# Graph layer and routed experts on one core: weight sums reduced for two chunks at once, ScalarE's comparisons moved ahead, x loaded behind the first blank tile

**Trace summary.** The page is one execution under the profiler, slowest core; times in us unless marked ns, Lnnn a source line. Parts: engine busy times, 40 slices in busy tenths (PEclk is TensorE's granted clock), DMA queues, the critical chain, the costliest instruction groups (busy, mean ns, idle before and its releaser), DMA issues. The chain is left out here.

```text
span 1576.5 us, 19481 instructions
## 1 busy us (share of the span) xinstructions
PE 1147.7 (73%) x6444; PEld 978.1 (62%) x6444; DVE 707.4 (45%) x2025; ACT 387.5 (25%) x879; POOL 582.3 (37%) x625
## 2 busy tenths in 40 slices
PE   3333534354353218999999989999999947999986
PEld 2222323343232117888888878888888837999985
DVE  8443533212121101344444442777777773545446
ACT  2132522312241000111111121111111112334346
POOL 5676666566666664000000000111111124555544
PEclk9999999656655558999999998999999967999998
DMA  7995000210000003333333204544444473222227
GB/s 245 379 394 212 1 1 1 78 48 1 1 1 1 0 5 126 125 126 125 126 126 126 84 0 156 198 161 159 172 146 159 161 239 111 72 72 72 71 62 244
DMA packets 79728, 180.76 MB, mean 115 GB/s; under 512 B 28994, under 2 KB 58316, under 8 KB 73228
## 3 DMA queue, kind: packets, MB, share of 16 engines
q1 hardware_dynamic: 48360, 151.67, 27.0%
q0 software_dynamic: 19776, 15.76, 3.8%
q10 hardware_dynamic: 11492, 12.07, 2.4%
HBM read 122.12 MB, written 57.33 MB: 114 GB/s over the span
## 5 line engine op out<-in xcount | busy, mean ns | idle before, releaser
L474 POOL DMA_INDIRECT weights_by_cell<-w_cell,cell x391 | 387.2, 990 | 218.9 <-issue 184.8
L1238 PE MATMUL ps<-w 128*128 128x256 f32 x1300 | 301.1, 385 | 1.1 <-ACT w L904 1.1
L1238 PE MATMUL ps<-x_rows,w 128*128 128x256 f32 x1250 | 285.0, 382 | 19.1 <-DVE w_cell L662 18.6
L522 POOL DMA_INDIRECT token_and_home_of_slot<-pair,slot_id x50 | 49.8, 995 | 623.8 <-DVE slot_id L832 616.2
L1238 PEld LDWEIGHTS ps<-x_rows,w 128*128 128x128 f32 x1250 | 238.0, 192 | 53.2 <-DVE w_cell L662 20.1
L1238 PEld LDWEIGHTS ps<-w 128*128 128x128 f32 x1300 | 243.0, 191 | 33.0 <-ACT w L904 2.6
L1046 PE MATMUL ps<-key_part,pick 128*128 128x256 f16 x196 | 56.1, 383 | 148.5 <-ACT layer L921 69.1
L1074 PEld LDWEIGHTS ps<-w,layer 128*128 128x128 bf16 x784 | 55.5, 115 | 110.0 <-issue 82.9
L1046 PEld LDWEIGHTS ps<-key_part,pick 128*128 128x128 f16 x196 | 15.7, 112 | 170.8 <-ACT layer L921 73.9
L1074 PE MATMUL ps<-w,layer 128*128 128x3 bf16 x784 | 53.9, 173 | 84.6 <-issue 68.5
L656 DVE TENSOR_TENSOR layer<-ps,w 128x1024 bf16<-128x1024 f32 x70 | 84.9, 1219 | 58.7 <-remote 42.6
(11 more groups left out here) (242 smaller groups left out, 1459.6 us busy)
## 6 DMA issues: line engine op xcount, KB each, us to landing
w<-weights_by_cell SPq DMA_DIRECT2D x49, 1600.0 KB
weights_by_cell<-w SPq DMA_DIRECT2D x26, 1600.0 KB
w<-in_L_ffn_w_dram SPq DMA_DIRECT2D x32, 512.0 KB
weights_by_cell<-w_cell,cell POOLq DMA_INDIRECT x391
w<-in_x_dram ACTq DMA_DIRECT2D x1, 3072.0 KB
hot<-in_x_dram ACTq DMA_DIRECT2D x24, 128.0 KB
normalised_rows<-hot ACTq DMA_DIRECT2D x24, 128.0 KB, 5.1
out_dram<-w SPq DMA_DIRECT2D x24, 128.0 KB
```

The source lines that it names most:

```text
L474: pool.indirect_dma_start(adj[:, :], bass.IndirectOffsetOnAxis(ap=cell[0:m, c:c + 1].bitcast(U32), axis=0), w_cell[0:m, n, half * CH + j:h ...
L522: pool.indirect_dma_start(home[:, :], bass.IndirectOffsetOnAxis(ap=slot_id[0:m, k, d:d + 1].bitcast(U32), axis=0), pair[0:m, k, d, :], Non ...
L1238: mm = pe.matmul(bank(k % 2, 0, D), ring[:, place_of(k), s * P:(s + 1) * P], tab[q][:, s, :], start=(s == 0), stop=(s == NT - 1))
```

**Old kernel.**

| | us |
|---|---|
| time, median of 3 runs | 1567.94 (1566.67 to 1576.37) |
| profiled execution, its own time | 1578.13 |
| its span | 1576.5 |
| PE busy | 1147.7 (73%) |
| DVE busy | 707.4 (45%) |
| ACT busy | 387.5 (25%) |
| POOL busy | 582.3 (37%) |

**Reference program.**

```python
row, col = (edge_index[0], edge_index[1])
ew = jnp.clip(jnp.abs(_safe(edge_weight.reshape(-1))), 1e-06, None)
deg = jax.ops.segment_sum(ew, col, num_segments=N) + 1.0
dis = jax.lax.rsqrt(deg)
for W, b, g, be in ((W1, b1, ln_g1, ln_b1), (W2, b2, ln_g2, ln_b2)):
    xw = h @ W
    msg = (dis[row] * ew * dis[col])[:, None] * xw[row]
    agg = jax.ops.segment_sum(msg, col, num_segments=N) + (dis * dis)[:, None] * xw
    h = relu(layernorm(agg + b)) + h
```

**Change tried.**

- DVE takes the sums of two chunks with one reduction (one bank holds both), from chunk 2 on; `w_ready` then rises by two. Chunks 0 and 1 stay single. It does so at every fourth pair instead of every second one.
- ScalarE compares an `ACT_PAIRS` pair right behind the last one in its order of work, not at its own place in the loop.
- x is loaded once the first blank tile is stored; the second blank tile waits for x, and the mean of x is taken at pair 9 and no longer at pair 14.
- The long iotas of GpSimd are cut in pieces; `limits` waits for the first eight constants only; the `unplaced` table has room of its own, so that ScalarE's products wait for its store no more.

```diff
--- before.py
+++ after.py
@@ -47,7 +47,7 @@
 VSIZE = NT * P * P
 ARING, MRING, DRING, DG = 3, 3, 3, 8
 KBANKS, ACT_BANK = 2, 2
-CONSTS, LATE_CONSTS = 5, 14
+CONSTS, LIMIT_CONSTS, LATE_CONSTS = 5, 8, 9 + 4 + 3 + 7
 PAD_DST, MID, BIG = 3400, 1600.0, 3.0e38
 PAIRS = -(-NT // 2)
 DEG_COLS = [g * P + half * SH + c for g in range(SG) for half in range(2) for c in range(0, min(SH, SBS - g * SH), DG)]
@@ -55,7 +55,7 @@
 HOT_LAST = HOT_FIRST + (3 * len(DEG_COLS) - 1) // HOT_STEP
 LOWS = -(-NT * P // 512)
 LOW_CHUNK = 8
-P_MEAN, P_PASSED, P_SHIFT, P_DEG = 14, 14, 22, HOT_LAST + 4
+P_MEAN, P_PASSED, P_SHIFT, P_DEG = 9, 14, 22, HOT_LAST + 4
 T_APPLY, APPLY_STEP, T_TAB, TAB_STEP, T_DEG = 46, 4, 88, 2, 2 * P_DEG
 T_SCALE = max(2 * P_DEG + 6, T_TAB + TAB_STEP * NT + 2)
 T_TILE, TILE_STEP = T_SCALE + 4, 2
@@ -69,6 +69,15 @@
 
 def by_act(p):
     return p in ACT_PAIRS
+
+
+def sums_of(m):
+
+    return range(m, m + 1) if m < 2 else range(2 * m - 2, min(2 * m, CHUNKS))
+
+
+def sums_with(n):
+    return n if n < 2 else 1 + n // 2
 
 
 def part_pair(g, j):
@@ -191,7 +200,6 @@
         blank = w1[:, RSIZE:RSIZE + HALF]
         key_gap = w1[:, RSIZE + HALF:RSIZE + HALF + 4 * SBE].rearrange("p (s h q) -> p s h q", s=2, h=2)
         passed = w1[:, RSIZE + HALF + 4 * SBE:RSIZE + HALF + 4 * SBE + NT * P].bitcast(BF16).rearrange("p (c d) -> p c d", c=SC)
-        unplaced = first_rows[:, :, :].rearrange("p n d -> p (n d)")[:, 0:2 * ROWTILES].bitcast(I32).rearrange("p (r c) -> p r c", c=2)
         xin = ring[:, 1:3, :].rearrange("p a f -> p (a f)").rearrange("p (n d) -> p n d", d=D)
         raw = ring[:, 0, :]
         e_int = raw[:, 0:1024].bitcast(I32).rearrange("p (g q) -> p g q", g=SG)
@@ -232,6 +240,7 @@
         hot = sb("hot", [P, DRING, P, DG], BF16)
         hot_hi = sb("hot_hi", [P, 2, NT, DG], BF16)
         hot_w = setup(DRING * 3 * NT * DG, BF16).rearrange("p (r k n b) -> p r k n b", r=DRING, k=3, b=DG)
+        unplaced = setup(2 * ROWTILES, I32).rearrange("p (r c) -> p r c", c=2)
         layer = sb("layer", [P, 2 * D + 3 * P + 1 + 2 * 3 * P + 3 * D])
         same = layer[:, 0:(MRING + 1) * 2 * SBE].bitcast(BF16).rearrange("p (r s h q) -> p r s h q", s=2, h=2, q=SBE)
         w_cell = sb("w_cell", [P, CHUNKS, 2 * CH])
@@ -351,8 +360,9 @@
                 for t in range(VT):
                     if t >= 2:
                         sp.wait_ge(blanked[t % 2], 16 * (t // 2 + t % 2))
+                    if t == 1:
+                        sp.wait_ge(x_in, 32)
                     if t == 3:
-                        sp.wait_ge(x_in, 32)
                         for k, a in enumerate((g["gw1"], g["gw2"])):
                             sp.dma_start(wmat[:, k, :, :], a.rearrange("(k p) d -> p k d", p=P)).then_inc(small_in, 16)
                         for k, name in enumerate(("gb1", "gg1", "gn1", "gb2", "gg2", "gn2")):
@@ -450,14 +460,16 @@
                           allow_small_or_imprecise_dtypes=True).then_inc(late_consts, 1)
                 pool.iota(v_of[:, :], pattern=[[P, VT]], base=0, channel_multiplier=1,
                           allow_small_or_imprecise_dtypes=True).then_inc(late_consts, 1)
-                pool.iota(lo_ref, pattern=[[1, P], [0, DG]], base=0, channel_multiplier=0,
-                          allow_small_or_imprecise_dtypes=True).then_inc(late_consts, 1)
+                for k in range(0, P, P // 4):
+                    pool.iota(lo_ref[:, k:k + P // 4, :], pattern=[[1, P // 4], [0, DG]], base=k, channel_multiplier=0,
+                              allow_small_or_imprecise_dtypes=True).then_inc(late_consts, 1)
                 pool.iota(hi_ref[:, :, :], pattern=[[1, NT], [0, DG]], base=0, channel_multiplier=0,
                           allow_small_or_imprecise_dtypes=True).then_inc(late_consts, 1)
                 pool.iota(unplaced[:, :, 1], pattern=[[1, ROWTILES]], base=2 * REGION, channel_multiplier=ROWTILES).then_inc(late_consts, 1)
                 pool.memset(unplaced[:, :, 0], 0).then_inc(late_consts, 1)
-                pool.iota(low, pattern=[[1, NT * P + 1]], base=0, channel_multiplier=0,
-                          allow_small_or_imprecise_dtypes=True).then_inc(late_consts, 1)
+                for k in range(0, NT * P + 1, 512):
+                    pool.iota(low[:, k:min(k + 512, NT * P + 1)], pattern=[[1, min(512, NT * P + 1 - k)]], base=k, channel_multiplier=0,
+                              allow_small_or_imprecise_dtypes=True).then_inc(late_consts, 1)
 
                 regs = [pool.alloc_register(f"blank_need{k}") for k in range(4)]
 
@@ -616,7 +628,7 @@
                 dve.wait_ge(cols_ready, 1)
 
                 def limits():
-                    dve.wait_ge(late_consts, LATE_CONSTS)
+                    dve.wait_ge(late_consts, LIMIT_CONSTS)
                     dve.wait_ge(ends_in, 16 * 5)
                     did(dve.tensor_copy(end_dst[:, :, 0], ends_i[:, :, 0, 0]))
                     link(dve.tensor_copy(end_dst[:, :, 1], ends_i[:, :, 1, 1]))
@@ -657,10 +669,12 @@
                                       bank(d % KBANKS).rearrange("p (s h q) -> p s h q", s=2, h=1).to_broadcast(wide),
                                       own.rearrange("p s (h q) -> p s h q", q=1).to_broadcast(wide), ALU.is_equal).then_inc(same_ready, 1)
 
-                def weigh(n):
-                    dve.wait_ge(wsum_ps, CH * (n + 1))
-                    dve.tensor_reduce(w_cell[:, n, :], bank(4 + n % 2, 0, 8 * CH).rearrange("p (j c) -> p j c", c=4)[:, :, 0:3],
-                                      AX_X, ALU.add).then_inc(w_ready, 1)
+                def weigh(m):
+                    lo, hi = sums_of(m)[0], sums_of(m)[-1] + 1
+                    dve.wait_ge(wsum_ps, min(SBS, CH * hi))
+                    dve.tensor_reduce(w_cell[:, lo:hi, :].rearrange("p n j -> p (n j)"),
+                                      bank(4 + m % 2, 0, 8 * CH * (hi - lo)).rearrange("p (j c) -> p j c", c=4)[:, :, 0:3],
+                                      AX_X, ALU.add).then_inc(w_ready, hi - lo)
 
                 def guard_h(k):
                     w = min(2, NT - 2 * k) * D
@@ -702,8 +716,8 @@
                     if p == P_MEAN:
                         dve.wait_ge(x_sum, NT)
                         dve.tensor_scalar(x_off[:, :], x_tot[:, :], -1.0 / D, None, ALU.mult).then_inc(x_mean, 1)
-                    if p % 2 and p > 4:
-                        weigh(p // 2 - 1)
+                    if p % 4 == 1 and p > 4:
+                        weigh(p // 4)
                     if p >= P_GUARD and (p - P_GUARD) % (APPLY_STEP // 2) == 0 and (p - P_GUARD) // (APPLY_STEP // 2) < PAIRS:
                         guard_h((p - P_GUARD) // (APPLY_STEP // 2))
                     for g in range(1, SG):
@@ -716,6 +730,7 @@
                 limits()
                 weigh(0)
                 limits_back()
+                dve.wait_ge(late_consts, LATE_CONSTS)
                 for j in range(21, PART_OPS + 1):
                     part(0, j)
                 for p in range(2, PAIRED):
@@ -743,7 +758,7 @@
                     if p == P_DEG + 2:
                         dve.wait_ge(std_deg, 1)
                         dve.reciprocal(dis[:, :], dis[:, :]).then_inc(dis_ready, 1)
-                weigh(CHUNKS - 1)
+                weigh(sums_with(CHUNKS - 1))
 
                 dve.wait_ge(low_ready, LOWS)
 
@@ -875,6 +890,7 @@
                               src[SFULL * SBE:E].rearrange("(s e) -> s e", s=1)).then_inc(edges_in, 16)
                 act.wait_ge(edges_in, 16 * 6)
                 act.wait_ge(weights_in, 16 * 5)
+                act.wait_ge(blanked[0], 16)
                 act.dma_start(xin[:, 0:NT - 1, :],
                               x[0:(NT - 1) * P, :].rearrange("(n p) d -> p n d", p=P)).then_inc(x_in, 16)
                 act.dma_start(xin[0:LAST, NT - 1, :], x[(NT - 1) * P:N, :]).then_inc(x_in, 16)
@@ -922,8 +938,10 @@
                                    key_gap.rearrange("p s h q -> p (s h q)"), ACT.Relu, bias=ones_f[:, 0:1], scale=-1.0).then_inc(same_by_act, 1)
 
                 for s in range(SBS):
-                    if s % 2 == 0 and by_act(s // 2):
-                        act_compare(s // 2)
+                    if s == 2 * ACT_PAIRS[0] - 5:
+                        act_compare(ACT_PAIRS[0])
+                    if s % 2 == 1 and by_act(s // 2) and s // 2 != ACT_PAIRS[-1]:
+                        act_compare(ACT_PAIRS[ACT_PAIRS.index(s // 2) + 1])
                     if s == T_DEG:
                         act.wait_ge(deg_ready, 1)
                         act.activation(dis[:, :], deg[:, :], ACT.Sqrt, bias=ones_f[:, 0:1]).then_inc(std_deg, 1)
@@ -944,8 +962,6 @@
                         t = (s - T_TAB) // TAB_STEP
                         if t < NT:
                             take_turned(t)
-                        if t == 0:
-                            act.wait_ge(unplaced_out, 16)
                         if t > 0:
                             take_product(t - 1)
                     if s >= T_SCALE:
```

(11 more changed lines are left out.)

**After the run.** The edit cost 1.1% of the run time.

The changed kernel takes 1590.58 us (median of 10 runs, 1578.55 to 1597.61) against 1571.63 us for the kernel before in the same series (10 runs). The ratio is 1.011, with a 95% interval of 1.0078 to 1.0141: slower by about 1%, 19 us by the medians.

A forecast was written before the change was run, and what follows sets the result against it. The prediction took the time of the last sum to set the first stage's end: 1568 - 10 (earlier comparisons) - 4 (fewer reductions) + 4 (later release of first chunks) = 1558 us, range 1518 to 1586 us.

The forecast's parts named there:

- The last sum, not the last store, sets the end of the stage: First 592 us: the aggregation starts behind DVE's last sum at 591.73 us, while GpSimd still has stores to issue.
- ScalarE's earlier comparison gives 10 us: First stage: comparing about two pairs earlier recovers 10 us of PE's 69.1 us idle for ScalarE's comparisons.
- Fewer reductions give 4 us, and the later release of each pair's first chunk costs 4: First stage: 23 fewer small reductions save 4 us of PE's 13.5 us wait; GpSimd starving earlier in places costs 4 us.
- The strongest way to the other side: Some ten starved stretches of GpSimd each last 2 to 3 us longer, holding PE: 1590 us; slower overall had chance 0.18.
- PE gets its instructions slowly while GpSimd issues: First stage: PE's 68.5 us idle with no named cause, before single small matmuls, is instructions reaching it slowly.
- x behind the first blank tile starts GpSimd 1 to 2 us sooner, off the path: Start of the first stage: the earlier blank tile may start GpSimd 1 to 2 us sooner, without counting in the sum.

**Why the prediction was wrong.**

The main cause of the outcome is the pairing of the sums, and the way by which it costs time is GpSimd's stream of indirect stores. The forecast was a gain of 10 us; the changed kernel took 19 us more (1590.6 for 1571.6 us). With the sums taken one chunk at a time again, it took 1572.9 us in place of 1590.6, the same as the kernel before (ratio 1.0025, 0.999 to 1.006). With the pairing as the only edit, the kernel before took 1584.6 us in place of 1570.3 (ratio 1.0073, 1.0036 to 1.0109).

How it comes about: while GpSimd issues indirect stores without a break, one every 1.27 us, the work of PE, DVE and ScalarE comes almost to a stop once some 20 us of the run have passed. It goes on when GpSimd runs out of sums. In the kernel before, GpSimd's pauses begin at 494.50, 540.73 and 587.10 us; 4.5 to 4.7 us into each comes a reduction that opens a burst of work on all the other engines, and 1.2 us behind it GpSimd stores again, as here:

```profile
545.40 0.18 DVE L662 TENSOR_REDUCE w_cell<-ps 128x8 f32<-128x24 f32 x1 [27.55 <-remote]
...
546.64 0.96 POOL L474 DMA_INDIRECT weights_by_cell<-w_cell,cell  x1 [5.91 <-issue]
```

A burst finishes a few chunks, GpSimd has stores for some 40 us, and the others slow down again. With single sums each finished chunk can be stored. With pairs, a chunk whose partner isn't finished can't. In the profiled executions the four kernels with the pairing had 27 to 36 stores still to start behind the last sum, the two without it 19 each. The last store came at 621.8 to 629.4 us with the pairing (leaving aside the kernel with added waits), at 614.0 and 616.0 us without. That the pairing lengthens the tail in this way, by holding finished chunks back, is read from the program and fits these counts; no run shows it by itself.

Behind the last sum the aggregation has all it needs for its first tiles, but the unbroken tail of stores holds it: in the changed kernel PE was busy 6.5 us of the 27 us from 590 to 617 us, and from the last sum until tile 1 of the aggregation (its second tile) was copied out took 52.1 us (577.21 to 629.30), where the kernel before took 18.2 us (591.73 to 609.89). That is how the two profiled executions come to lie 19.4 us apart at that point: 33.9 us more in the tail, less the 14.5 us by which the last sum came earlier. How this splits is that of one execution: the same code up to the last sum, run with waits added only behind it, had that sum at 591.3 us.

That the stores hold the others is shown by two runs. With the same stores broken up at the end (GpSimd waits for the aggregation's tiles 1 to 4 in turn), the kernel took 1560.3 us, 30 us less than the changed one, although its last store came 24 us later. With the stores replaced by tiny memsets, the last sum came at 228 us and not at 577 us, and the kernel took 1203.6 us (one execution).

Step by step:

- "The last sum, not the last store, sets the end of the stage": wrong, and the step that failed first. In the kernel before the two ends lay close enough to hide it (591.7 and 616.0 us, with tile 1 out at 609.9). In the changed kernel the last sum came 14.5 us earlier and tile 1 was out 19.4 us later. With the pairing as the only edit the last sum came 3.3 us later (595.07 for 591.73), and tile 3 was out 15.6 us later (650.89 for 635.34).
- "ScalarE's earlier comparison gives 10 us": the wait that it was meant to remove did go, 69.1 to 12.6 us. It gave nothing: with the comparisons at their old place in the changed kernel the wait was 55.2 us and the time 1586.5 us, against 1590.6 us with them moved; and with single sums and the comparisons moved the time was that of the kernel before. PE's other waits grew in its place, as one expects where the stores set what it can do.
- "Fewer reductions give 4 us, and the later release of each pair's first chunk costs 4": the term that was mis-sized. The pairing alone measured +14.4 us (1584.6 less 1570.3). The strongest way to the other side had named it, starved stretches that last longer because two chunks must be finished, with 1590 us. It was given a chance of about one in five only. The stretches themselves fit: GpSimd's idle time before its stores was 232.2 us with the pairing alone and 218.9 us without, and its last store came 13.4 us later (629.39 for 615.95). In the changed kernel they fit in part: 222.2 us, of which 7.4 us lay ahead of the first store where the kernel before had 12.6 us, so 8.5 us more in the stream, and a last store only 6.2 us later. The rest of its loss is the longer tail, which that way did not name.
- "PE gets its instructions slowly while GpSimd issues": right that PE is held, and the row of single matmuls 1.4 to 2.8 us apart with no semaphore to wait for bears it out. What was missed is how far it goes. The work of ScalarE, DVE and SyncE stops as well and resumes at one time (591.7 to 592.0 us before; ScalarE and SyncE at 629.30 us after). In each of these places they wait for a result of PE, so the records do not tell whether these engines are held themselves or PE's signal comes late. Had the hold been followed to its end, PE's wait for ScalarE would have been priced near nothing, and a longer tail of stores behind the last sum as a loss.
- "x behind the first blank tile starts GpSimd 1 to 2 us sooner, off the path": it started 4.0 us sooner, at 19.38 us for 23.40, and this was off the path: with the pairing taken back, the rest of the change gave no time.

What stays open is which part of the chip the stores take from PE, and whether from the other engines too. It isn't the DMA engines' time: they are 2% busy from 590 to 617 us. The Trainium skill, "DMA: Bandwidth & Descriptors", section "SWDGE vs HWDGE vs iDMA", says that a core inside GpSimd computes the descriptors of such a DMA and writes them to rings in SBUF, and that the DMAs of all issuing engines interleave on the same 16 engines. The trace agrees as far as it goes, with a GpSimd that is busy 0.97 us of each 1.27 us; it doesn't tell what of this holds PE. The instruction fetch was a candidate. The Trainium skill, "Runtime: NRT & Kernel Launch", section "Instruction fetch mechanics", says that instructions are fetched in blocks of 256 (16 KiB) by DMA ahead of their use, at a cost that is mostly hidden. The blocks are there in the trace (queue 8: 54 packets of together 0.88 MB, 16 KB each), but from 590 to 629 us that queue moved none, and the other instruction queue a single packet of 0.01 MB. Nor would a late fetch of PE's by itself explain ScalarE, which had a single copy to make and made it 31 us behind PE's last matmul of tile 1. No run here separates the fetch from the passing of semaphores, so neither is claimed.

**What to carry to other kernels.**

Where GpSimd issues a long unbroken run of indirect DMAs, look at what the other engines do beside it, stretch by stretch, before any of their waits is priced: a wait inside such a run may be worth nothing until the run itself is shorter or broken up. Here 56 us less of PE's wait for one engine (69.1 to 12.6) gave no time. Release work to the issuing engine in small pieces and early, and keep the backlog of stores behind the last input small; if a backlog can't be avoided, make GpSimd wait now and then for the progress of the engines that set the end. Here two lines that make GpSimd wait took 30 us off.

**What the runs showed of the hardware that was not expected.**

- A store of GpSimd comes every 1.27 us (0.97 us busy, 0.30 us between). The other engines run almost freely beside the first stores of a run: in the changed kernel the last wait of more than 3 us ended at 568.70 us, and PE kept its rate until about 589 us, some 20 us. From there on PE made one matmul each 1.4 to 2.8 us where it makes one each 0.24 us else.
- Waits for PE outlast PE's work by far: DVE's last reduction in the kernel before started at 591.73 us, 18 us behind the last recorded matmul that it needs (573.48 us), and the copy of ScalarE in the changed kernel at 629.30 us, 31 us behind the last one of its tile. SyncE waits for the same signal of PE as that copy and goes on in the same moment, 629.30 us, about 4 us behind GpSimd's last instruction (625.22 us). The other way the signal was prompt in one place inside such a run: DVE's comparison in the kernel before ended at 566.32 us (565.09 and 1.23 us), and PE, which waited for it, loaded its weights at 566.36 us.
- The granted clock of TensorE falls with the hold. With PE busy 7.1 of 39 us, it is 0.58 and then 0.50 in the changed kernel from 590 to 629 us (mostly, then wholly, the lower of its two levels, 1.2 GHz); with the tail broken up and PE busy throughout it is 1.00 from 605 us on.
- With the tail broken up, waits of 2.4 and 0.9 us between rounds of eight stores, behind a first one of 20.4 us, went with a PE at its full rate over 40 us. How short a wait would do is not shown.
- Leaving the 391 stores out took 387 us off this kernel (1590.6 to 1203.6 us), though the DMA engines were 2% busy beside them in the stretches from 590 us on.
